# Edge layer 0 of a graph network: sums inside a tile, dense stores, one mending of crossing runs, and a node stage that gathers its rows

### What is the reference?

```python
m = relu(concat([x[src], x[dst]], -1) @ W_msg + b_msg)         # per edge
agg = segment_sum(m, dst, num_segments=n)
cnt = segment_sum(ones, dst, num_segments=n)
agg = agg / maximum(cnt, 1.0)[:, None]                         # mean per node
h = concat([x, agg], -1) @ W_upd + b_upd                       # per node
h = where(h >= 0, h, prelu_a[0] * h)
out = (h - mean(h, 0)) * rsqrt(var(h, 0) + 1e-5) * gamma + beta
x1 = layernorm(x + out)
```

### What does the change do?

Edge layer 0 no longer multiplies messages by `W_upd`, carries no row, counts by no extra column and scatters nothing. Each tile sums its own runs: `runs` is one where an edge's lane equals the first lane of its run, so the sum of a run in a tile lands on that lane. All 512 rows of a group are stored densely to `rows0`. One-hot matmuls in bf16 (`ohp`, `oha`) count the edges of every node into one PSUM bank over all groups. When all groups are through, VectorE turns the counts into the row number of each node (`lastc`; nodes without edges point to a zero row) and the inverse count (`invc`), and sums of runs that cross tiles are worked out by two scans over the 392 tiles and added into `rows0` by four indirect DMAs. The node stage then gathers the rows of its nodes with four indirect DMAs a group, scales them by `invc`, transposes them and multiplies by the second half of `W_upd`. Buffers are in rings of four where they were in pairs; the clearing of `sums0` goes, that of `sums1` moves from edge layer 0 to the node stage; the loops of GpSimd are unrolled; semaphores are cleared and reused once, between the two node stages. Positions are kept in bf16 in both edge layers.

```diff
@@ setup @@
-                with act.Fori(0, GROUPS) as g:
-                    act.dma_start(group_rows(sums0, g, D), blank[:, :, 0:D]).then_inc(cleared0, 16)
...
@@ edge layer 0, sync @@
-                    sp.dma_start(drow[u][:, :], dst_row[bass.ds(g, 1), :].rearrange("o q -> (o q)").partition_broadcast(P)
-                    sp.dma_start(frow[u][:, :], masks[bass.ds(g, 1), 2, :]).then_inc(rows_in[u], 16)
-                    sp.dma_start(group_rows(sums1, g, ROWA), blank[:, :, :]).then_inc(cleared1, 16)
+                    need(sp, osum_sb, g + 1, gate)
+                    sp.dma_start(group_rows(rows0, g, D), osum[u][:, :, :]).then_inc(stored[u], 16)
+                run_ring(sp, [(load_windows_and_positions, 0), (store, 6)], EG)
...
+                sp.dma_start(lrow[:, :, :], rows0[0:EP, :].rearrange("(g q) d -> g q d", q=G)[:, 0:TILES, :]).then_inc(l_in, 16)
@@ edge layer 0, gpsimd @@
-                        pool.indirect_dma_start(
-                            out=sums0, out_offset=bass.IndirectOffsetOnAxis(ap=sidx[u][:, k:k + 1], axis=0),
-                            in_=osum[u][:, k, :], in_offset=None, bounds_check=NP - 1, oob_is_err=False).then_inc(scattered[u], 16)
+                for g in range(EG):
+                    i, u = g // RING, g % RING
+                    need(pool, turned, g - RING + 1)
+                    for k in range(TILES):
+                        pool.indirect_dma_start(
+                            out=xe[u][:, k, :], out_offset=None, in_=x,
+                            in_offset=bass.IndirectOffsetOnAxis(ap=srcc[:, g * TILES + k:g * TILES + k + 1], axis=0)
+                        ).then_inc(gathered[u], 16)
+                    gather_wide(pool, g, x, xw[u], dstc, wide, win_in[u], (i + 1) * (16 * TILES), wide_in, whole)
+                pool.wait_ge(crow_sb, 1)
+                for k in range(TILES):
+                    pool.indirect_dma_start(
+                        out=rows0, out_offset=bass.IndirectOffsetOnAxis(ap=pidx[:, k:k + 1], axis=0),
+                        in_=crow[:, k, :], in_offset=None, compute_op=ALU.add).then_inc(patched, 16)
@@ edge layer 0, tensor @@
-                    nc.tensor.matmul(ps_m[:, :], wm[:, 0, :], xT[0][u][:, :], start=True, stop=False)
-                    nc.tensor.matmul(ps_m[:, :], wm[:, 1, :], xT[1][u][:, :], start=False, stop=True).then_inc(m_ps, 1)
-                        last = nc.tensor.matmul(ps_u[:, k * D:(k + 1) * D], mT[u][:, k * P:(k + 1) * P], wu[:, 1, :],
-                        nc.tensor.matmul(ps_a[k][:, 0:D + 1], same[u][:, k, :], mu[u][:, k, :], start=True, stop=False)
-                        need(pe, carry_ready, g * TILES + n)
-                        nc.tensor.matmul(ps_a[k][:, 0:D + 1], frow[u][:, k * P:(k + 1) * P], carry[(n + 1) % 2][:, :],
+                    for k in range(TILES):
+                        last = nc.tensor.matmul(ps_h[:, 0:ET], ohp[u % 2][:, k, :], oha[u % 2][:, k, :],
...
+                    nc.tensor.matmul(ps_m[:, :], ones16[:, :], bm16[:, :, :].rearrange("p k d -> p (k d)"), start=True, stop=False)
+                    for j in range(2):
+                        for k in range(TILES):
+                            last = nc.tensor.matmul(ps_m[:, k * D:(k + 1) * D], xT[j][u % 2][:, k * P:(k + 1) * P], wm[:, j, :],
...
+                    for k in range(TILES):
+                        last = nc.tensor.matmul(ps_s[u % 2][:, k * D:(k + 1) * D], runs[u % 2][:, k, :], msg[u % 2][:, k, :],
+                run_ring(pe, [(turn, 0), (pick_rows, 0), (messages, 1), (count, 0), (sums, 2)], EG)
@@ edge layer 0, vector @@
+                    for k in range(TILES):
+                        nc.vector.tensor_scalar(ohp[u % 2][:, k, :], along16[:, 0:P], histc[:, 0, bass.ds(g * TILES + k, 1)], None,
+                                                ALU.is_equal)
+                        last = nc.vector.tensor_scalar(oha[u % 2][:, k, :], along16[:, P:P + ET], histc[:, 1, bass.ds(g * TILES + k, 1)],
+                                                       None, ALU.is_equal)
...
+                    nc.vector.tensor_tensor(runs[u % 2][:, :, :], along[:, :].unsqueeze(1).broadcast_to([P, TILES, P]),
+                                            flc[:, bass.ds(g * TILES, TILES)].unsqueeze(2).broadcast_to([P, TILES, P]),
+                                            ALU.is_equal).then_inc(runs_sb, 1)
...
+                    nc.vector.tensor_copy(osum[u][:, :, :], ps_s[u % 2][:, :].rearrange("p (k d) -> p k d", k=TILES)
+                                          ).then_inc(osum_sb, 1)
+                run_ring(dve, [(choose, 0), (spread, 0), (take, 2), (collect, 1)], EG)
@@ node stage @@
-                    sp.dma_start(sn[u][:, :, :], group_rows(sums0, i * 2 + u, D)).then_inc(sums_in[u], 16)
+                    sp.dma_start(group_rows(sums1, g, ROWA), blank[:, :, :]).then_inc(cleared1, 16)
...
+                for g in range(GROUPS):
+                    u = g % RING
+                    need(pool, mean_sb, g - RING + 1)
+                    for k in range(TILES):
+                        pool.indirect_dma_start(
+                            out=sn[u][:, k, :], out_offset=None, in_=rows0,
+                            in_offset=bass.IndirectOffsetOnAxis(ap=lastc[:, g * TILES + k:g * TILES + k + 1], axis=0)
+                        ).then_inc(sums_in[u], 16)
...
-                    for k in range(TILES):
-                        last = nc.tensor.matmul(ps_h[u][:, k * P:(k + 1) * P], sn[u][:, k, :], ident[:, :],
+                        last = nc.tensor.transpose(ps_s[u % 2][:, k * P:(k + 1) * P], mean[u % 2][:, k, :], ident[:, :])
+                    nc.tensor.matmul(ps_h[u % 2][:, :], wu[:, 1, :], sT[u % 2][:, :], start=False, stop=True).then_inc(h_ps, 1)
...
+                    nc.vector.tensor_tensor(mean[u % 2][:, :, :], sn[u][:, :, :],
+                                            invc[:, bass.ds(g * TILES, TILES)].unsqueeze(2).broadcast_to([P, TILES, D]), ALU.mult
```

More of the change, by code:

```diff
@@ L39 @@
 LN_LINKS = 13
+RING = 4
 WINDOW = 2 * P
@@ L91, in run_groups, with run_ring, step, ring_count @@
             body(i, u)
+def run_ring(eng, stages, groups):
+    deepest = max(lag for _, lag in stages)
+    first, last = -(-deepest // RING) + 1, groups // RING
+    def step(i, u, least, most):
+        for stage, lag in stages:
+            if least <= lag <= most:
+                stage(i + (u - lag) // RING, (u - lag) % RING)
+    for g in range(RING * first):
+        step(g // RING, g % RING, 0, g)
+    with eng.Fori(first, last) as i:
+        for u in range(RING):
+            step(i, u, 0, deepest)
+    for g in range(RING * last, groups + deepest):
+        step(g // RING, g % RING, g - groups + 1, deepest)
+def ring_count(groups, u):
+    return (groups - u + RING - 1) // RING
 def inv_sqrt_steps(nc, y, v, t):
@@ L207, in pb, with release, semr @@
             return ctx.enter_context(nc.psum_tensor(name, list(shape), F32))
+        held = []
         def sem(name):
-            return top.enter_context(nc.semaphore(name))
+            held.append(nc.alloc_semaphore(name=name))
+            return held[-1]
+        def release(kept=()):
+            nc.clear_and_free_semaphores([s for s in held if s not in kept])
+            held[:] = list(kept)
+            nc.all_engine_barrier()
         def sem2(name):
             return [sem(f"{name}{u}") for u in range(2)]
+        def semr(name):
+            return [sem(f"{name}{u}") for u in range(RING)]
         ident = sb("ident", [P, P])
@@ L270, in build @@
             ps = pb("ps_setup", ctx=ctx)
+            first, firstlane = sb("first", [EG, 2, G], F32, ctx), sb("firstlane", [EG, G], F32, ctx)
+            ends, spann = sb("ends", [EG, 2, TILES], F32, ctx), sb("spann", [EG, 2, TILES], F32, ctx)
+            rowno, rownof = sb("rowno", [EG, TILES], I32, ctx), sb("rownof", [EG, TILES], F32, ctx)
+            alongi, alonga = sb("alongi", [P, P], I32, ctx), sb("alonga", [P, ET], I32, ctx)
+            coli, colj = sb("coli", [P, ET], I32, ctx), sb("colj", [P, ET], I32, ctx)
+            bmsgb, bmrest, bmpart = sb("bmsgb", [P, D], F32, ctx), sb("bmrest", [P, D], F32, ctx), sb("bmpart", [P, D], BF16, ctx)
+            lanes_sb, lanes_ps, spans_in = sem("lanes_sb"), sem("lanes_ps"), sem("spans_in")
             loaded = sem("loaded")
-            zeros, made = sem("zeros"), sem("made")
+            made = sem("made")
             tables_ready = sem("tables_ready")
@@ L387, in _ @@
                 chain(nc.vector.tensor_scalar(widef[:, :], widef[:, :], float(WINDOW - 1), None, ALU.is_gt))
-                dve.wait_ge(made, 4)
+                dve.wait_ge(made, 10)
                 chain(nc.vector.tensor_copy(lanef[:, :], lanes[:, :]))
                 chain(nc.vector.tensor_copy(lane[:, :], lanec[:, :]))
-                chain(nc.vector.tensor_tensor(lanef[:, :], lanef[:, :], pos[:, :], ALU.subtract))
```

(181 more changed lines are left out.)

299 lines of the change are left out of this document (154 added, 145 removed).

### What does the profiler show before the change?

The page is one execution under the profiler, slowest core; times in us unless marked ns, Lnnn a source line. Parts: engine busy times, 40 slices in busy tenths (PEclk is TensorE's granted clock), DMA queues, the critical chain, the costliest instruction groups (busy, mean ns, idle before and its releaser), DMA issues. The chain is left out here.

```text
span 4273.5 us, 86878 instructions
## 1 busy us (share of the span) xinstructions
PE 3418.7 (80%) x17350; PEld 2603.2 (61%) x17350; DVE 2728.7 (64%) x9778; ACT 1223.9 (29%) x3039; POOL 2503.4 (59%) x3341
## 2 busy tenths in 40 slices
PE   0788889888887996999998988898888886666665
PEld 0566666666665664777776666666666654565655
DVE  1334334343333667888885676666667665999999
ACT  0111111111112444666662111111211111333333
POOL 0566666666664222333335777777777776666665
PEclk9877777787777998999996676766666776777777
DMA  9544444454444895666664444444444443444444
GB/s 257 169 137 146 136 144 138 141 146 137 139 143 127 293 290 186 217 216 221 216 207 134 116 117 113 116 112 113 115 116 117 112 114 93 163 159 160 160 159 132
DMA packets 557287, 665.11 MB, mean 156 GB/s; under 512 B 69555, under 2 KB 325008, under 8 KB 557234
## 3 DMA queue, kind: packets, MB, share of 16 engines
q1 hardware_dynamic: 445842, 527.34, 40.0%
q0 software_dynamic: 58016, 111.44, 9.5%
q10 hardware_dynamic: 53376, 25.77, 2.2%
HBM read 445.97 MB, written 237.84 MB: 160 GB/s over the span
## 5 line engine op out<-in xcount | busy, mean ns | idle before, releaser
L1051 POOL DMA_INDIRECT gl<-xl,gidxa x392 | 434.2, 1108 | 185.2 <-issue 101.2
L1064 POOL DMA_INDIRECT sums<-osuma,sidxa x392 | 427.9, 1092 | 195.6 <-issue 188.4
L514 POOL DMA_INDIRECT sums<-osum,sidx x392 | 392.7, 1002 | 248.1 <-issue 175.7
L499 POOL DMA_INDIRECT xe<-in_x,gidx x392 | 383.0, 977 | 173.2 <-issue 89.3
L825 POOL TENSOR_SCALAR x<-r,ty 128x128 f32<-128x128 f32 x392 | 229.2, 597 | 379.6 <-DVE ty L166 379.6
L645 DVE RECIPROCAL rcnt<-ps_a 128x1 f32<-128x1 f32 x392 | 65.5, 167 | 460.9 <-ACT carry L598 459.4
L1093 PE MATMUL psa_z<-picka,xwa 128*128 128x128 f32 x1568 | 353.7, 370 | 0.0
L1347 PE MATMUL ps_o<-wout,el 128*128 128x128 f32 x784 | 153.8, 357 | 229.9 <-DVE el L1410 229.9
L1093 PEld LDWEIGHTS psa_z<-picka,xwa 128*128 128x128 f32 x1568 | 320.1, 284 | 0.0
L1133 PE MATMUL psa_a<-pay,samea 128*128 128x132 f32 x784 | 238.2, 397 | 90.0 <-ACT osuma L1162 90.0
L542 PE MATMUL ps_x<-pick,xw 128*128 128x128 f32 x1568 | 301.7, 371 | 1.6 <-DVE pick L623 1.6
(11 more groups left out here) (196 smaller groups left out, 8792.6 us busy)
## 6 DMA issues: line engine op xcount, KB each, us to landing
xw<-in_x SPq DMA_DIRECT2D x392, 128.0 KB
xn<-in_x SPq DMA_DIRECT2D x196, 256.0 KB, 3.0
x<-x SPq DMA_DIRECT2D x196, 256.0 KB, 3.0
xwa<-xr SPq DMA_DIRECT2D x392, 128.0 KB
sums<-blank SPq DMA_DIRECT2D x98, 272.0 KB
sn<-sums SPq DMA_DIRECT2D x98, 272.0 KB, 2.7
xl<-xlo SPq DMA_DIRECT2D x98, 264.0 KB, 3.0
ln<-xl SPq DMA_DIRECT2D x98, 264.0 KB, 2.9
```

The costliest lines, as they stand in the source:

```text
L499: pool.indirect_dma_start(out=xe[u][:, k, :], out_offset=None, in_=x, in_offset=bass.IndirectOffsetOnAxis(ap=gidx[u][:, 0, k:k + 1], axis= ...
L514: pool.indirect_dma_start(out=sums0, out_offset=bass.IndirectOffsetOnAxis(ap=sidx[u][:, k:k + 1], axis=0), in_=osum[u][:, k, :], in_offset ...
L1051: pool.indirect_dma_start(out=gl[u][:, k, :], out_offset=None, in_=xl_t, in_offset=bass.IndirectOffsetOnAxis(ap=gidx[u][:, 0, k:k + 1], ax ...
L1064: pool.indirect_dma_start(out=sums1, out_offset=bass.IndirectOffsetOnAxis(ap=sidx[u][:, k:k + 1], axis=0), in_=osum[u][:, k, :], in_offset ...
```

### What were the times without the change?

| | before |
|---|---|
| median of 3 runs | 4277.52 us (4267.19 to 4293.67) |
| span of the profiled execution | 4273.5 us |
| PE (TensorE) busy | 3418.7 us, 80% |
| DVE (VectorE) busy | 2728.7 us, 64% |
| ACT (ScalarE) busy | 1223.9 us, 29% |
| POOL (GpSimd) busy | 2503.4 us, 59% |
| DMA | 665.11 MB in 557,287 packets, mean 156 GB/s |

### What happened to the run time?

Change in run time: +0.63%.

| | before | after |
|---|---|---|
| median | 4275.21 us (4267.19 to 4293.67, 6 runs) | 4308.24 us (4289.87 to 4317.41, 6 runs) |
| span of the profiled execution | 4273.5 us | 4309.8 us |
| PE busy | 3418.7 us | 3278.8 us |
| POOL busy | 2503.4 us | 2398.3 us |
| moved | 665.11 MB | 598.22 MB |

The ratio after to before is 1.0063, 95% interval 1.0038 to 1.0088: slower by about 0.6%. TensorE and GpSimd are busy for less time, less is moved, and yet the kernel takes longer. The page of the kernel after shows where to look: its slices are 108 us each, and slices 9 to 16 have a lower PE and a lower PEclk.

The account below looks back on a forecast made before the run. The prediction took TensorE to bound edge layer 0 and GpSimd's serial gathers the node stage: 4278 - 60 - 275 + 204 + 40 = about 4187 us; it predicted 4185 us, range 4050 to 4300.

Parts of the forecast that it names:

- Setup: Before edge layer 0: dropping the 98 clearing stores starts the stage near 60 us instead of 120, 60 us gained.
- Edge layer 0: Edge layer 0: without scatters and carry, TensorE sets the pace, 9.7 us a group instead of 12.5, 275 us gained.
- The 24 fp32 matmuls: Edge layer 0, each group on TensorE: 24 matmuls of 128 columns at 373 ns, 9.0 us.
- the bf16 matmuls: Edge layer 0, each group on TensorE: five bf16 matmuls, put at 1.0 us together.
- Mending between the stages: Between edge layer 0 and the node stage: a serial chain with both pipelines empty, some 40 us added.
- The node stage: First node stage: 392 indirect gathers one after another on GpSimd take 472 us against 268, 204 us lost.
- the sign: Whole kernel: faster by over 1% at 0.68, within 1% at 0.17, slower by over 1% at 0.15.
- The price of the gathers: Node stage on GpSimd: each indirect gather costs 974 ns plus 0.23 us of idle issue.
- The prediction's own case for a slower kernel: Node stage gathers at 1.5 us each (590 us), edge layer 0 only at 11.5 us a group: about 4400 us.

### Why was the prediction wrong?

The prediction said 4185 us, faster by 2%; the kernel took 4308 us against 4275.

Setup: the stores that clear the table of sums took 102 us, and without them edge layer 0 was to start 60 us earlier. Its first gather came at 52 us instead of 118: right.

Edge layer 0: the scatters and the carried row go, and TensorE was to set the pace, 9.7 us a group, 275 us gained. It ran at 8.6 us a group, and 402 us were gained. That GpSimd would no longer hold TensorE up was right; the pace was not TensorE's work alone, and the sum came as near as it did by luck. The 24 fp32 matmuls were put at 373 ns each, 9.0 us. But 373 ns is the mean length of one record in the trace; an fp32 matmul leaves two records there, which overlap, and a transpose leaves one. By the busy time of the rows a window matmul took 388 ns before the change (99.3 us for 256 matmuls, 512 records) at a granted clock of 0.76, and 312 ns after it at 0.92; a message or sum matmul then took 0.26 us and a transpose 0.15. Together the rows of the 24 come to 409.5 us in 66 groups, 6.2 us a group, and the bf16 matmuls to 1.3 where 1.0 was set. The rows overlap, so they add up to more than the engine's busy time: TensorE was busy 6.6 us of a turn of 8.5 and waited 1.9, which was not foreseen: the window matmuls of a group start 0.1 us after VectorE has made their one-hot tiles, and VectorE makes these behind its copy of the sums that TensorE has just finished. This too is program order on VectorE, read from the trace; no run changed it.

Mending between the stages: set at 40 us, took 27.

The node stage: its 392 gathers, one after another on GpSimd at 1.20 us, were to make it 472 us long. This is the step that failed, and it alone turned the sign: the stage took 748 us, 474 more than before and 276 more than predicted. The price of the gathers was nearly right: with VectorE's PReLU put two groups behind the average, nothing else changed, GpSimd issued without a break at 1.27 us a gather, the stage took 512 us and the kernel 4066.25 us, 4.9% faster than before. But in the kernel as changed the gathers were not the limit. With all of them replaced by one dense load a group, in the same order (the rows are then not those of the right nodes), the kernel still took 4304.93 us. What the prediction left out is that the change puts VectorE at both ends of the stage: it now scales the rows before the transposes, and it still does PReLU and statistics after the product. Before, the loaded sums went straight to TensorE, which in that stage waited for loads and for ScalarE, 39 us in all, and in no row for VectorE. The average of a group stands behind the PReLU of the group two before it on VectorE, and the product of a group behind the next group's transposes on TensorE, so the stage runs average, transposes, product, bias, PReLU, statistics, average, each waiting for the one ahead: 7.56 us in the trace, in which VectorE is busy 2.5 us and GpSimd's four gathers need 5.0.

The main cause, then, is this loop of dependences in the node stage, two of whose links are the order of instructions on VectorE and on TensorE. The order on VectorE alone accounts for 242 us of the kernel (4308.24 less 4066.25), and for 236 of the 276 us by which the stage missed its forecast; the prediction had this wait at nothing.

The prediction's own case for a slower kernel was another one, gathers at 1.5 us each and edge layer 0 at 11.5 us a group. Neither came about (a gather took 1.27 us where nothing held it up, edge layer 0 ran at 8.6 us a group), and its total of 4400 us does not follow from its terms, which add up to about 4480.

A part of the loop's length is the clock. TensorE waits in every turn, 2.9 us in the one shown, and its granted clock in the stage averages 0.72, a mix of its two levels, 1.2 and 2.4 GHz, where the same stage averaged 0.98 before the change. A pass of the 512-column fp32 product lasts 931 to 988 ns, against 592 to 594 ns at a granted clock of 1.00. Filling the wait with matmuls into an unread bank, eight for each group, brought the clock to 1.00, the stage from 748 to 605 us and the kernel to 4162.61 us. So of the 236 us by which the loop exceeds the stage with the order changed (748 less 512), 143 come back with the clock, with no change of order; the shares are not additive, since a changed order raises the clock too, to 0.88. The Trainium skill, "TensorE: Matmul & The Clock Gate", Part 1, says that "the default state is throttled, and activity releases the throttle"; the run with the filled wait agrees, 0.72 to 1.00. The same page, in "Loop structure matters more than you think", says of a copy out of PSUM that it "doesn't break PE warmth", in a loop where the next matmuls follow immediately. Here they do not: TensorE waits for VectorE in every turn, and the granted clock averaged 0.72.

What is not settled: how far edge layer 0 would shorten if VectorE made the one-hot tiles ahead of the copy; no run tried it. Nor was the order on TensorE, the loop's other link of program order, changed in any run.

### What carries over to other kernels?

When a change gives an engine a second task in a pipelined stage, ahead of one that it already has, write down one turn from that engine back to itself and add up its links: if the sum exceeds the work of the busiest engine, the stage runs at the sum, though its transfers would allow a faster pace. The order of the tasks on that engine is then a cheap thing to change: one group more of distance between the two tasks was worth 242 us here. Matmul durations from a stretch with one granted clock should not be carried to a stage that will keep TensorE busier, or less busy, without a second estimate at the other level.

### What did the runs show of the hardware?

- Work that nobody needs can shorten a loop: eight bf16 matmuls a group in TensorE's wait took the granted clock from 0.72 to 1.00 and 143 us off a stage of 748 us.
- With dense loads and the PReLU two groups behind the average, the stage took 305 us and moved 353 GB/s with the DMA engines busy all the time (a run that leaves out the choice of rows, measured once); the same stage had 284 GB/s at a share of 0.88 before the change.
- A gather of 128 rows of 512 bytes kept GpSimd 0.945 to 1.00 us in the node stage and 1.05 us in edge layer 0, and 0.30 us passed to the next one. In the node stage all nodes without edges name one zero row; the gathers were not slower to issue for it. What they cost the stage depended on the loop: at most 19 us with it, 207 us with the PReLU two groups behind.
